# Retention in whole batches, expert tiles with their weights in the array, gathers ahead of scatters

## What was changed

In the retention, a unit becomes a whole batch: the scores of all four row groups, two masks, and all eight value matmuls in an order that alternates the column groups. The `keep_busy` matmul inside the loop is gone, the projections use two PSUM banks in turn, and scores wait for both masks of the batch before. In the expert tiles ScalarE copies the 512 gate and 512 up columns of the tile's expert into a buffer of fixed place (`tile_w`), with its own read of the offset; TensorE holds pieces of 128 of these columns as the stationary operand and streams the turned rows, so the product comes out with the inner features on the partitions; the four turns of the product and ScalarE's copy of them are gone, and the down product comes one tile after the gate, not two. GpSimd issues the gather for three tiles on ahead of the scatter. The diff is cut to its core; what is left out follows from the new numbering.

```diff
@@ ret_tensor
-        aT = sb("ret_aT", [P, 3, 2, 2, S], scope=a_scope)
+        aT = sb("ret_aT", [P, 2, 4, 2, S], scope=a_scope)
...
         def ret_tensor(e):
             def project(G, which):
                 n = 3 * G + which
-                if n:
-                    e.wait_ge(R.free7, n)
+                bank = 6 + n % 2
+                if n >= 2:
+                    e.wait_ge(R.free7, n - 1)
                 if which == 0:
                     e.wait_ge(L.x_T0 if G < NG // 2 else L.x_T1, 16)
-                    e.matmul(ps[:, 7, :], W("ret_q"), x_T[:, group(G), :], start=True, stop=True).then_inc(R.full7, 1)
+                    ins = e.matmul(ps[:, bank, :], W("ret_q"), x_T[:, group(G), :], start=True, stop=True)
                 elif which == 1:
-                    e.matmul(ps[:, 7, :], W("ret_k"), x_T[:, group(G), :], start=True, stop=True).then_inc(R.full7, 1)
+                    ins = e.matmul(ps[:, bank, :], W("ret_k"), x_T[:, group(G), :], start=True, stop=True)
                 else:
                     for i in range(GB):
-                        ins = e.matmul(ps[:, 7, i * S:(i + 1) * S], x_T[:, G * GB + i, :], W("ret_v"),
+                        ins = e.matmul(ps[:, bank, i * S:(i + 1) * S], x_T[:, G * GB + i, :], W("ret_v"),
                                        start=True, stop=True)
-                    ins.then_inc(R.full7, 1)
-
-            def scores(u):
-                b, h = divmod(u, 2)
+                ins.then_inc(R.full7, 1)
+
+            def scores(b):
                 G, i = divmod(b, GB)
                 s = G % 2
-                if u >= 2:
-                    e.wait_ge(R.masked, u - 1)
-                keep_busy(e, 2 * h, 1)
-                e.wait_ge(R.free7, 3 * G + 3)
-                for q in range(2):
-                    g = 2 * h + q
+                if b:
+                    e.wait_ge(R.masked, 2 * b)
+                e.wait_ge(R.free7, 3 * G + 2)
+                for g in range(4):
                     ins = e.matmul(ps[:, g, 0:2 * S].rearrange("p (j t) -> p j t", j=2),
                                    kT[32 * g:32 * g + 32, s, i * S:(i + 1) * S],
                                    qB[32 * g:32 * g + 32, s, :, i * S:(i + 1) * S], start=True, stop=True)
                 ins.then_inc(R.scored, 1)
 
-            def values(u):
-                b, h = divmod(u, 2)
+            def values(b):
                 G, i = divmod(b, GB)
-                e.wait_ge(R.masked, u + 1)
+                e.wait_ge(R.masked, 2 * b + 2)
+                e.wait_ge(R.free7, 3 * G + 3)
                 if G >= 2:
                     e.wait_ge(R.y_copied, G - 1)
-                for n in (0, 2, 1, 3):
-                    g, j = 2 * h + n // 2, n % 2
-                    ins = e.matmul(ps[32 * g:32 * g + 32, 4 + G % 2, i * S:(i + 1) * S], vB[:, G % 2, i, g, j, :],
-                                   aT[:, u % 3, n // 2, j, :], start=j == 0, stop=j == 1)
+                for j in range(2):
+                    for g in range(4):
+                        ins = e.matmul(ps[32 * g:32 * g + 32, 4 + G % 2, i * S:(i + 1) * S], vB[:, G % 2, i, g, j, :],
+                                       aT[:, b % 2, g, j, :], start=j == 0, stop=j == 1)
                 ins.then_inc(R.av, 1)
 
             e.wait_ge(setup, FILLER)
             e.wait_ge(L.proj, 16)
             for w in range(3):
                 project(0, w)
-            for u in range(RU + 1):
-                if u < RU:
-                    scores(u)
-                if u % 8 in (1, 2, 3) and u // 8 + 1 < NG:
-                    project(u // 8 + 1, u % 8 - 1)
-                if u >= 1:
-                    values(u - 1)
+            for b in range(NB + 1):
+                G, i = divmod(b, GB)
+                if b < NB:
+                    scores(b)
+                if b >= 1:
+                    values(b - 1)
+                if i < 3 and G + 1 < NG:
+                    project(G + 1, i)
             e.wait_ge(L.mats, 16)
...
@@ ret_vector
-            for u in range(RU):
-                h = u % 2
-                e.wait_ge(R.scored, u + 1)
-                if u >= 3:
-                    e.wait_ge(R.av, u - 2)
-                e.tensor_tensor(aT[:, u % 3, :, :, :].rearrange("p g j t -> p g (j t)"),
-                                ps[:, 2 * h:2 * h + 2, 0:2 * S],
-                                decay_T[:, 4 * h:4 * h + 4, :].rearrange("p (g j) t -> p g (j t)", g=2),
-                                ALU.mult).then_inc(R.masked, 1)
-                if u % 8 == 4 and u >= 8:
-                    y_stats(u // 8 - 1)
+            for b in range(NB):
+                e.wait_ge(R.scored, b + 1)
+                if b >= 2:
+                    e.wait_ge(R.av, b - 1)
+                for h in range(2):
+                    e.tensor_tensor(aT[:, b % 2, 2 * h:2 * h + 2, :, :].rearrange("p g j t -> p g (j t)"),
+                                    ps[:, 2 * h:2 * h + 2, 0:2 * S],
+                                    decay_T[:, 4 * h:4 * h + 4, :].rearrange("p (g j) t -> p g (j t)", g=2),
+                                    ALU.mult).then_inc(R.masked, 1)
+                if b % GB == 2 and b >= GB:
+                    y_stats(b // GB - 1)
...
@@ buffers
-        hS = sb("tile_h", [P, 2, I0], scope=m_scope)
-        hT = sb("tile_hT", [P, 2, I0], scope=m_scope)
+        tile_w = sb("tile_w", [P, 2, 2, I0], scope=m_scope)
+        hT = sb("tile_h", [P, 2, I0], scope=m_scope)
...
@@ tiles_tensor
+            def chunk(weights, k, at):
+                return weights[:, k * P:n0 - (KC - 1 - k) * P][:, bass.ds(at, P)]
+
             def offset(j):
                 at[j] = e.value_load(exp_i[0:1, j:j + 1], min_val=0, max_val=(NE0 - 1) * I0)
 
             tile_turn(0)
             e.wait_ge(M.exp_i, 1)
             offset(0)
-            for j in range(NT + 2):
+            for j in range(NT + 1):
                 if j < NT:
                     bg = 2 * (j % 2)
                     e.wait_ge(M.xT, j + 1)
+                    e.wait_ge(M.wide, j + 1)
                     if j >= 2:
                         e.wait_ge(M.g, j - 1)
-                    e.matmul(ps[:, bg, :], xgT[:, j % NX, :], gate_f[:, bass.ds(at[j], I0)],
-                             start=True, stop=True).then_inc(M.gate_up, 1)
+                    for k in range(KC):
+                        ins = e.matmul(ps[:, bg, k * P:(k + 1) * P], tile_w[:, j % 2, 0, k * P:(k + 1) * P], xgT[:, j % NX, :],
+                                       start=True, stop=True)
+                    ins.then_inc(M.gate_up, 1)
                     if j >= 2:
                         e.wait_ge(M.h2, j - 1)
-                    e.matmul(ps[:, bg + 1, :], xgT[:, j % NX, :], up_f[:, bass.ds(at[j], I0)],
-                             start=True, stop=True).then_inc(M.gate_up, 1)
+                    for k in range(KC):
+                        ins = e.matmul(ps[:, bg + 1, k * P:(k + 1) * P], tile_w[:, j % 2, 1, k * P:(k + 1) * P], xgT[:, j % NX, :],
+                                       start=True, stop=True)
+                    ins.then_inc(M.gate_up, 1)
                     if j + 1 < NT:
                         offset(j + 1)
                 if j + 1 < NT:
                     tile_turn(j + 1)
-                if 1 <= j <= NT:
+                if j >= 1:
                     t = j - 1
                     e.wait_ge(M.h2, t + 1)
                     if t >= 2:
-                        e.wait_ge(M.hT, t - 1)
+                        e.wait_ge(M.y_out, t - 1)
                     for k in range(KC):
-                        ins = e.transpose(ps[:, 4 + t % 2, k * P:(k + 1) * P], hS[:, t % 2, k * P:(k + 1) * P], ident)
-                    ins.then_inc(M.h_turned, 1)
-                if j >= 2:
-                    t = j - 2
-                    e.wait_ge(M.hT, t + 1)
-                    if t:
-                        e.wait_ge(M.y_out, t)
-                    for k in range(KC):
-                        ins = e.matmul(ps[:, 7, 0:C], hT[:, t % 2, k * P:(k + 1) * P],
-                                       down_f[:, k * P:n0 - (KC - 1 - k) * P][:, bass.ds(at[t], C)],
+                        ins = e.matmul(ps[:, 4 + t % 2, 0:C], hT[:, t % 2, k * P:(k + 1) * P], chunk(down_f, k, at[t]),
                                        start=k == 0, stop=k == KC - 1)
                     ins.then_inc(M.down, 1)
...
@@ tiles_scalar
+            def weights_in(j):
+
+                at = e.value_load(exp_i[0:1, j:j + 1], min_val=0, max_val=(NE0 - 1) * I0)
+                if j >= 2:
+                    e.wait_ge(M.gate_up, 2 * j - 2)
+                e.copy(tile_w[:, j % 2, 0, :], gate_f[:, bass.ds(at, I0)])
+                e.copy(tile_w[:, j % 2, 1, :], up_f[:, bass.ds(at, I0)]).then_inc(M.wide, 1)
+
+            e.wait_ge(L.moe0, 48)
+            e.wait_ge(M.exp_i, 1)
+            weights_in(0)
             turn_out(0)
-            for j in range(NT + 1):
-                if j < NT:
```

(59 more changed lines are left out.)

## The computation

```python
# first attention: S_t = gamma*S + k v^T, y = q S, then a norm over each head's outputs
def step(S, qkv_t):
    q_t, k_t, v_t = qkv_t
    S = g * S + k_t[..., :, None] * v_t[..., None, :]
    y_t = jnp.einsum('bhde,bhd->bhe', S, q_t)
    return (S, y_t)
...
# experts: h is the stream, t its norm
logits = jnp.einsum('th,eh->te', t, gate_w)
top_vals, top_idx = jax.lax.top_k(logits, TOP_K)
rw = jax.nn.softmax(top_vals, axis=-1)
...
for e in range(NUM_EXPERTS):
    g = jnp.einsum('th,ih->ti', t, gate_proj[e])
    u = jnp.einsum('th,ih->ti', t, up_proj[e])
    oe = jnp.einsum('ti,hi->th', jax.nn.silu(g) * u, down_proj[e])
    out = out + comb[:, e:e + 1] * oe
return h + out.reshape(B, S, H)
```

## The kernel as it stood

| what | before |
|---|---|
| time, median of 3 runs | 1480.76 us |
| the profiled execution: own time, span | 1491.13 us, 1489.1 us |
| busy: PE, PEld, DVE, ACT, POOL | 76%, 56%, 52%, 35%, 41% |
| retention loop, first mask to last (L309) | 19.3 to 141.0 us |
| granted PE clock, 80 to 140 us and PE busy | 1.00, 60.00 of 60 us |
| expert tile loop, first to last `tile_y` (L1564) | 547.8 to 793.0 us |
| granted PE clock, 700 to 750 us and PE busy | 1.00, 45.58 of 50 us |
| granted PE clock, 500 to 547 us (routing) and PE busy | 0.56, 22.09 of 47 us |
| one gather's issue, one scatter's issue on POOL (L1570, L1582) | 977 ns, 1014 ns |
| one turned input out of PSUM on ACT (L1531) | 0.46 us |

### Profiler output for the unedited kernel

How to read it: one execution, slowest core, us unless ns; L and a number is a source line. 1 busy time by engine, 2 the same in 40 slices (tenths; PEclk the granted TensorE clock), 3 DMA queues, 4 the chain that set the end, 5 groups by cost and what they waited for, 6 DMA issues and landing times. The chain is left out here.

```text
span 1489.1 us, 31607 instructions
## 1 busy us (share of the span) xinstructions
PE 1129.3 (76%) x12236; PEld 830.5 (56%) x12236; DVE 767.6 (52%) x2116; ACT 513.8 (35%) x1005; POOL 612.5 (41%) x793
## 2 busy tenths in 40 slices
PE   8998578878757369999893469999999995316740
PEld 3454455666546235566552458888888894214530
DVE  1444667898868842222225664455544553571214
ACT  1221545556322024444441222345544443003410
POOL 0000345565633235555552152435544522035864
PEclk7999798999965579999997685899988897656875
DMA  9000120010001001111113210010011101001234
GB/s 390 2 1 1 48 72 23 23 44 2 2 8 43 7 18 38 39 38 40 35 37 102 99 60 2 2 37 22 18 37 37 37 17 30 0 1 32 41 34 120
DMA packets 42352, 60.92 MB, mean 41 GB/s; under 512 B 5329, under 2 KB 34516, under 8 KB 40800
## 3 DMA queue, kind: packets, MB, share of 16 engines
q1 hardware_dynamic: 31968, 45.78, 9.0%
q0 software_dynamic: 10240, 13.12, 4.3%
HBM read 44.21 MB, written 15.20 MB: 40 GB/s over the span
## 5 line engine op out<-in xcount | busy, mean ns | idle before, releaser
L950 DVE TENSOR_REDUCE x_peak<-ps 128x4 f32<-128x308 f32 x256 | 113.1, 474 | 144.5 <-PE ps L866 141.6
L865 PE MATMUL ps<-x_kB,x_qT 32*128 32x256 f32 x512 | 157.7, 476 | 6.8 <-POOL x_kB L1119 3.7
L149 POOL TENSOR_SCALAR veps<-mv 128x4 f32<-128x4 f32 x64 | 14.7, 229 | 312.9 <-DVE mv L144 312.8
L695 POOL TENSOR_TENSOR x_d<-x_r,x_m 128x648 f32<-128x648 f32 x64 | 105.5, 1650 | 86.9 <-DVE x_m L558 85.8
L884 PE MATMUL ps<-x_qT,x_kB 32*128 32x128 f32 (+1 forms) x1280 | 139.5, 334 | 1.5 <-ACT x_mT L1087 1.2
L1582 POOL DMA_INDIRECT moe_y<-tile_y,rt_dst x72 | 73.0, 1014 | 97.2 <-DVE tile_y L1564 96.9
L884 PEld LDWEIGHTS ps<-x_qT,x_kB 32*128 32x128 f32 (+1 forms) x1280 | 110.7, 203 | 2.4 <-issue 1.4
L1557 DVE TENSOR_TENSOR tile_h<-tile_g,ps 128x512 f32<-128x512 f32 x72 | 49.5, 687 | 115.0 <-PE ps L1501 115.0
L1059 ACT ACTIVATE x_pT<-ps 128x512 f32<-128x512 f32 x128 | 76.5, 597 | 89.9 <-PE ps L887 86.8
L866 PEld LDWEIGHTS ps<-x_kB,x_qT 32*128 32x128 f32 x512 | 104.3, 216 | 3.1
L309 DVE TENSOR_TENSOR ret_aT<-ps,decay_T 128x512 f32<-128x512 f32 x64 | 44.2, 691 | 92.0 <-PE ps L246 91.7
(11 more groups left out here) (352 smaller groups left out, 2834.7 us busy)
## 6 DMA issues: line engine op xcount, KB each, us to landing
x_ctx<-ctx_win SPq DMA_DIRECT2D x8, 768.0 KB, 4.3
x_ctx<-ctx_rep SPq DMA_DIRECT2D x8, 720.0 KB, 5.2
moe_y<-moe_y SPq DMA_DIRECT2D x16, 256.0 KB, 3.2
expert_w<-w_T SPq DMA_DIRECT2D x3, 1024.0 KB, 7.1
x_T_sb<-x_T SPq DMA_DIRECT2D x2, 1024.0 KB, 7.9
x_tok_sb<-x_tok SPq DMA_DIRECT2D x1, 2048.0 KB, 14.3
expert_w<-gate_T SPq DMA_DIRECT2D x1, 2048.0 KB, 19.5
expert_w<-up_T SPq DMA_DIRECT2D x1, 2048.0 KB, 23.6
```

Of the source, the lines that this page charges most:

```text
L695: e.tensor_tensor(c_d[:, u % 2, :, :, 0:WIN], windows(u), c_m[:, u % 2, :].unsqueeze(1).unsqueeze(3).broadcast_to([P, 3, 8, WIN]), ALU.sub ...
L865: e.matmul(to[:, :, 0:64].rearrange("p j (t k) -> p j t k", t=2), q_g, first, start=True, stop=True)
L950: e.tensor_reduce(a_peak[:, b % 2, g, 4 * att:4 * att + 4], ps[:, QUERY_BANKS[u % 3], 0:4 * SK].rearrange("p (j k) -> p j k", j=4), AX.X, ...
```

## Timing with the edit

The kernel now needs 7.1% less time.

The changed kernel takes 1377.09 us (median of 4 runs, 1371.22 to 1381.02) against 1477.85 us for the kernel before (4 runs, 1469.56 to 1489.95): a ratio of 0.929, 95% interval 0.924 to 0.934, about 101 us less. The predicted time was 1422 us, with a range of 1394 to 1462 us.

The account below looks back on a forecast made before the run. The prediction took both changed loops to be bound by TensorE working back to back at clock 1.00, until another engine sets the pace. 1481 - 30 (retention) - 29 (expert tiles) gave 1422 us, range 1394 to 1462.

Parts of the forecast that it names:

- forecast of 30 us for the retention: Retention loop: 32 batches fall from 121.7 us to about 90 us, 30 us saved.
- that of 29 us for the tiles: Expert tiles: a tile falls from 3.45 to 3.05 us, 0.40 us x 72, or 29 us saved.
- Gathers ahead of scatters were said to free nothing: Expert tiles: the earlier gather frees nothing, since a tile needs only 2.0 us of GpSimd's issues.
- Both loops were said to be bound by TensorE working back to back: Retention and expert tiles: at clock 1.00, what leaves TensorE leaves the span, until another engine takes over the pace.
- A tile was put at 3.05 us with 0.7 us of ScalarE for the offset read and the waits: Expert tiles: ScalarE's SiLU, input turn and two copies make 2.26 us, offset read and waits perhaps 0.7 more; 3.05 taken.
- TensorE was forecast at 2.9 us: Expert tiles: the four turns go, gate and up in pieces cost 0.89 us, leaving TensorE some 2.9 us a tile.
- The retention's ring: Retention: scores until the first mask 0.75 us, two masks of 0.69 us, handing over 0.3 us; 2.5 us a batch.
- Projections and values were to stick out by 0.3 us in every batch: Retention: they run on TensorE during the masks and stick out by perhaps 0.3 us, making 2.8 us x 32.
- The filler's part: Retention loop before: the filler holds 0.32 us of TensorE in each unit of 1.51 us.
- The way to a slower kernel: Both stages: TensorE at half clock, retention 128 us; ScalarE's tile 3.8 us; about 1512 us; slower by over 1%: 0.06.

## Review

### Why the prediction was wrong

The direction was right and the size was not: about 101 us came off, 59 had been forecast. By stage lengths in the two traces the retention loop lost 52.0 us, since whole batches without a filler need TensorE less and hide the projections under VectorE's masks, and the tile loop lost 47.9 us, since the gather no longer waits behind the scatter and TensorE, then the bound, has less to do. The forecast of 30 us for the retention fell short by 22.0 us in its loop and by 5.1 us ahead of it, where nothing had been forecast; that of 29 us for the tiles fell short by 18.9 us. On the side of the expert tiles two steps failed and the length of a tile was mis-sized; in the retention the length of a batch was mis-sized, and the start was left out.

**Gathers ahead of scatters were said to free nothing, because a tile needs only 2.0 us of GpSimd's issues. That step failed, and it hid the edit that was worth most of those tested singly.** With the order of the two swapped alone, in the kernel before, the tile loop fell from 245.2 to 221.3 us and the time by about 25 us. With the whole change made except the order, the loop stayed at 240.6 us: turning the weights into the stationary operand alone saved 4.6 us, and the order on top of it another 43.3 (40.3 us of time). So the 29 us forecast for the tiles hung on the part that had been put at nothing. The issues' busy time says nothing here, since what counted was a ring through latencies. It can be read in the timeline of the kernel before, about 661 to 669 us, which had not been followed step by step:

```profile
...
661.68 0.29 DVE L1564 COPY tile_y<-ps 128x128 f32<-128x128 f32 x1 [0.70 <-PE ps L1521]
...
662.78 1.02 POOL L1582 DMA_INDIRECT moe_y<-tile_y,rt_dst  x1 [0.86 <-DVE tile_y L1564]
...
664.10 0.98 POOL L1570 DMA_INDIRECT tile_x<-moe_rows,rt_src  x1 [0.30 <-PE ps L1482]
...
666.62 0.14 PEld L1482 LDWEIGHTS ps<-mats_sb,tile_x 128*128 128x128 f32 x1 [0.60 <-DMA tile_x<-moe_rows,rt_src]
...
668.33 0.29 DVE L1564 COPY tile_y<-ps 128x128 f32<-128x128 f32 x1 [0.70 <-PE ps L1521]
```

VectorE copies a product (661.68); 1.10 us later GpSimd starts that tile's scatter, 1.32 us later, behind the scatter, the gather of a later tile; 2.52 us later this has landed and the turn begins, named as waiting for it; and 1.71 us later stands the copy of the product two tiles on. That is 6.65 us for two tiles, 3.33 a tile, while TensorE's own work was 3.16 us, gate to gate, in the same kernel with the gather ahead, where no gather was waited for. Taking 0.37 us a tile off TensorE (3.16 to 2.79) could help little while the ring stayed. With the gather ahead, it follows the scatter of one tile earlier, so the same round spans three tiles, by an estimate from these distances 2.2 us each (6.65 / 3), and TensorE's work sets the pace.

**Both loops were said to be bound by TensorE working back to back.** For the retention that was true (122.00 of 122 us busy). For the tiles it was false, and TensorE's busy time there, 45.58 us of 50 from 700 to 750 us, already left room. Over 560 to 660 us it was busy for 94.70 us, yet the wait for the gather stood in the profile, mostly ahead of the turn's weight load (560 to 670 us; total us, times, longest us):

```profile
...
PEld ps L1482 <- DMA tile_x<-moe_rows,rt_src: 25.9, 29, 1.9
...
PE ps L1482 <- DMA tile_x<-moe_rows,rt_src: 4.6, 9, 1.1
```

The Trainium skill warns of this in "Perfetto Trace Analysis", section "Identifying the Most-Contended Engine": busy time of matmuls is a poor measure of how near TensorE is to its limit, because matmuls are pipelined. The trace agrees: 94.70 of 100 us busy left 5 us of room, while the order alone took 10% off the loop (245.2 to 221.3 us) and brought that busy time to 100.00. The busy time of the weight loads was 60.15 us before, 68.51 with the order alone and 99.27 in the changed kernel; at 68.51 TensorE had no room left either.

**A tile was put at 3.05 us with 0.7 us of ScalarE for the offset read and the waits; it took 2.78 us.** TensorE was forecast at 2.9 us and took 2.79. ScalarE's two copies took 0.62 and 0.61 us, and the idle time before the first of them, offset read included, is 12.8 us over 69 tiles, 0.19 us each:

```profile
...
L1537 ACT COPY tile_w<-expert_w 128x512 f32 x69 | 42.7, 619 | 12.8 <-issue 12.8
...
L1550 ACT ACTIVATE tile_g<-ps 128x512 f32<-128x512 f32 x70 | 41.8, 597 | 2.4 <-PE ps L1501 1.5
L1529 ACT ACTIVATE tile_xT<-ps,cols_sb 128x128 f32<-128x128 f32 x69 | 31.5, 457 | 28.4 <-PE ps L1481 28.4
```

Its work of 2.29 us a tile stays under TensorE's.

**The retention's ring, in which scores wait for both masks of the batch before, was right in kind and too long: 2.5 us a batch forecast, 2.12 to 2.13 measured.** Its terms as forecast add up to 2.43 us, rounded up to 2.5, and 121.7 less 90 us is nearer 32 than 30. Two masks back to back take 1.29 us, not 1.38, and the hand-over from the second mask to the next scores takes 0.05 us, not 0.3. Projections and values were to stick out by 0.3 us in every batch; only the 21 batches with a projection are longer, by about 0.15 us (2.28 against 2.13). So 2.8 us x 32, 90 us, became 69.7 us in all.

**The filler's part held.** Forecast at 0.32 us a unit, its removal alone shortened the loop by 22.8 us, from 121.7 to 98.9; by the later units it was worth 0.29 us each, about 19 us, and the other 4 us stand at the loop's start, with the clock. The rest to 69.7 is whole batches: 27.0 us with a single projection bank, and 2.2 us for the second. Without the filler, 64 units of 1.19 us were about 75 us and the 21 projections made up the other 24 us, 1.1 us each; in whole batches TensorE has time left under the masks, and a projection costs 0.15 us. The room comes from packing: scores of four row groups hold TensorE for 0.64 us where two did for 0.63, and eight value matmuls for 0.58 us where four did for 0.56. The Trainium skill has the rule in "TensorE: Matmul & The Clock Gate", section "Part 3: Packing small matmuls — row/col tiling": matmuls in different 32-row or 32-column tiles of the array run at the same time; the trace agrees with those numbers. The order in which the column groups are issued did not matter (70.1 us with the old order).

**The way to a slower kernel did not come.** It was TensorE at half clock without the filler, and offset reads that make ScalarE the slowest. Without the filler the granted clock was 1.00 over the whole retention loop, with TensorE busy for 60.97 of 70 us, and ScalarE kept up. A gain that was not forecast is the start: in the changed kernel TensorE stands still for ScalarE 1.84 us between the first projections, the granted clock stays at 1.00 and the first mask comes at 14.2 us; with one bank it comes at 18.3 us, after TensorE has stood still for 2.98 us and its matmuls have doubled in length. In the kernel before the same stop of 2.96 us was followed by a granted clock of 0.50 from 14 to 28 us, which reached into the loop: the first three intervals between masks took 10.57 us where the same three of a later group took 6.65. So some 4 of the loop's 52.0 us came from the clock at the start and not from the loop's new shape.

In sum, by stage lengths: the expert tiles gave 47.9 us, of which the order of gather and scatter alone gives 23.9, the weights in the array alone 4.6, and 19.4 come only with both; the retention gave 52.0 us in the loop, of which 22.8 went with the filler alone (some 4 of them the clock at the loop's start), and about 5 ahead of the first mask.

### What to carry to other kernels

Before taking work off an engine that is busy 95% of a loop, follow one tile round through every engine and queue until it meets itself, adding the distances between starts; if that ring is longer than the engine's own work, shorten the ring first. In a queue that works in order, put the transfer that something will wait for ahead of the one that itself has to wait. Give work with no hurry, like the projections, a place under a wait that the loop has anyway.

### What the runs showed of the hardware that had not been expected

- The hand-over from VectorE to TensorE took 0.05 us (masks end at 67.07, scores start at 67.12), while GpSimd started a scatter 0.8 us after the copy that it waited for had ended (661.68 + 0.29 to 662.78).
- Two masks of 128x512 issued in a row took 1.29 us, against 0.69 us for one alone.
- A float32 product of 512 columns cost TensorE nearly the same in one piece as in four of 128 columns with their weight loads: 0.87 us in the kernel before and 0.89 us in the changed one from start to start, both at a granted clock of 1.00.
